# Causal masks of the 512- and 384-key score units moved from TensorE products into VectorE's maximum

### Which function is being tuned?

```python
# x: (8, 512, 256); 16 heads of 16
xn = layernorm(x)
q, k, v = split(xn @ w_qkv.T)
scores = einsum('bqhd,bkhd->bhqk', q, k) * SCALE
scores = scores + (1.0 - tril(ones((t, t)))) * -10000.0
attn = softmax(scores, axis=-1)
s = (einsum('bhqk,bkhd->bqhd', attn, v)).reshape(b, t, 256) @ w_out.T
x = x + s * silu(ffn(xn))        # gated ffn, hidden 768
# second layer: a long convolution by FFT, and a mixture of 20 experts, 2 chosen for each row
...
```

### Which lines change?

For the four units of 512 and 384 keys in each group the mask products are gone. VectorE computes each head of such a unit with one operation that adds a row mask (zeros, then the 128 x 128 block) to the scores in PSUM, scales by -1, writes the result back over the scores and takes the minimum: the negated maximum. That is two operations where there was one over both heads, and a small memset before them. The units of 256 and 128 keys stay as they were. The mask lies behind 512 f16 zeros, which also serve as the zeros that were in `nothing`.

```diff
-                        pe.matmul(out, qs[:, hd, P * qt:P * qt + P], ks[:, hd, 0:keys], start=n % a_bank == 0,
-                                  stop=False, skip_group_check=True)
-                    for n in range(len(heads) // a_bank):
+                        last = pe.matmul(out, qs[:, hd, P * qt:P * qt + P], ks[:, hd, 0:keys], start=n % a_bank == 0,
+                                         stop=a_bank == 1, skip_group_check=True)
+                    for n in range(len(heads) // a_bank if a_bank > 1 else 0):
                         diagonal = PS[:, slot + n, 0:keys * a_bank].rearrange("p (a k) -> p a k", a=a_bank)
                         last = pe.matmul(diagonal[:, :, keys - P:keys], ident16[:, :],
-                                         mask16[:, :].unsqueeze(1).to_broadcast([P, a_bank, P]),
+                                         mask_row[:, 2 * C:2 * C + P].unsqueeze(1).to_broadcast([P, a_bank, P]),
                                          start=False, stop=True, skip_group_check=True)
...
-                    _, all_of = scores_of_unit(slot, u)
-                    dve.tensor_reduce(out=Mneg[:, 0, qt, heads[0]:heads[-1] + 1], in_=all_of, op=ALU.max, axis=AX.X,
-                                      negate=True).then_inc(S["maxed"], 1)
+                    places, all_of = scores_of_unit(slot, u)
+                    if keys <= 256:
+                        dve.tensor_reduce(out=Mneg[:, 0, qt, heads[0]:heads[-1] + 1], in_=all_of, op=ALU.max, axis=AX.X,
+                                          negate=True).then_inc(S["maxed"], 1)
+                    else:
+                        dve.memset(idle_m[:, u:u + 1], 0.0)
+                        for j, scores in zip(heads, places):
+                            last = dve.tensor_tensor_reduce(
+                                out=scores, in0=scores, in1=mask_row[:, 2 * C + P - keys:2 * C + P], scale=-1.0,
+                                scalar=1e30, op0=ALU.add, op1=ALU.min, accum_out=Mneg[:, 0, qt, j:j + 1])
+                        last.then_inc(S["maxed"], 1)
```

More of the change, by code:

```diff
@@ L103, in program @@
         chosen = keep("chosen", [P, B, NT, TOPK])
-        nothing = keep("nothing", [P, C])
+        nothing_at = cursor[0]
+        mask_row = keep("mask_row", [P, 2 * C + P], F16)
         tile_col = keep("tile_col", [P, 1])
@@ L110, in program @@
         chf = keep("chf", [P, NT, TOPK])
-        ramp = keep("ramp", [P, P])
+        ramp = keep("ramp", [P, NE])
         onehot_at = cursor[0]
@@ L119, in program @@
         xn2 = keep("xn2", [P, NT, C])
-        masks_at = cursor[0]
         before = keep("before", [P, P], F16)
@@ L123, in program @@
         ident16 = keep("ident16", [P, P], F16)
-        mask16 = keep("mask16", [P, P], F16)
         Wqkv_at = cursor[0]
@@ L177, in program @@
         idle_v = keep("idle_v", [P, 2])
+        idle_m = keep("idle_m", [P, 6])
         idle_a = keep("idle_a", [P, 1])
@@ L265, in program @@
         assert cursor[0] <= early_at + size(mrow.shape, F32) + size(stats.shape, F32)
-        bo2b = at("bo2b", [P, C], masks_at)
+        bo2b = at("bo2b", [P, C], nothing_at)
         cursor[0] = onehot_at
@@ L278, in program, with nothing @@
         PS = ctx.enter_context(nc.psum_tensor("PS", [P, 8, T], F32))
+        def nothing():
+            return mask_row[:, 0:2 * C].bitcast(F32)
         def f(ap):
@@ L667, in stack @@
                     sp.dma_start(f(qs[M0:M0 + 2, GH * g:GH * g + GH, :]),
-                                 nothing[0:2, :].unsqueeze(1).to_broadcast([2, GH * T // C, C])
+                                 nothing()[0:2, :].unsqueeze(1).to_broadcast([2, GH * T // C, C])
                                  ).then_inc(S["stack_in"][g], 16)
@@ L695, in clear_spare @@
                     sp.dma_start(slots_in.rearrange("(e r) d -> r e d", r=CAP)[0:P, :, :],
-                                 nothing[:, :].unsqueeze(1).to_broadcast([P, NE, C])).then_inc(S["spare_clear"], 16)
+                                 nothing()[:, :].unsqueeze(1).to_broadcast([P, NE, C])).then_inc(S["spare_clear"], 16)
                 def load_filter():
@@ L751, in load_weights @@
                     sp.dma_start(bg2b[:, :], bg2.partition_broadcast(P)).then_inc(rest_in, 16)
-                    sp.dma_start(ramp[:, :], ramp_c.partition_broadcast(P)).then_inc(rest_in, 16)
+                    sp.dma_start(ramp[:, :], ramp_c[:, 0:NE].partition_broadcast(P)).then_inc(rest_in, 16)
                     sp.dma_start(tile_col[:, :], ramp_c.rearrange("o p -> p o")).then_inc(rest_in, 16)
@@ L1671, in clear_queries @@
                     dve.memset(f(qs[:, GH * g:GH * g + GH, :]), 0.0).then_inc(q_zero, 1)
-                dve.memset(nothing[:, :], 0.0).then_inc(q_zero, 1)
+                dve.memset(mask_row[:, 0:2 * C], 0.0).then_inc(q_zero, 1)
                 clear_queries(0)
@@ L1774, in _ @@
                 pool.memset(neghalf[:, :], -0.5)
-                pool.memset(mask16[:, :], 0.0).then_inc(w_ms, 1)
+                pool.memset(mask_row[:, 2 * C:2 * C + P], 0.0).then_inc(w_ms, 1)
                 pool.memset(ones16[:, :], 1.0).then_inc(w_ms, 1)
@@ L1779, in _ @@
                                    pattern=[[1, P]], channel_multiplier=-1)
-                pool.affine_select(out=mask16[:, :], in_=mask16[:, :], compare_op=ALU.is_ge, fill=MASK, base=0,
+                pool.affine_select(out=mask_row[:, 2 * C:2 * C + P], in_=mask_row[:, 2 * C:2 * C + P], compare_op=ALU.is_ge, fill=MASK, base=0,
                                    pattern=[[-1, P]], channel_multiplier=1).then_inc(w_ms, 1)
```

### What does the profiler show before the change?

One profiled execution on the slowest core, in us unless ns is written; L12 is line 12 of the kernel. 1 busy time (PEld: TensorE's weight loads), 2 busy tenths in 40 slices (PEclk: granted clock), 3 DMA queues, 4 the chain that ended last, 5 costly groups with the idle time before them and its releaser, 6 DMA issues. The chain is left out here.

```text
span 1064.6 us, 19168 instructions
## 1 busy us (share of the span) xinstructions
PE 957.3 (90%) x5936; PEld 725.3 (68%) x5936; DVE 714.8 (67%) x1459; ACT 483.8 (45%) x888; POOL 343.6 (32%) x610
## 2 busy tenths in 40 slices
PE   1879999999999999999999999964899989999995
PEld 1766776776776776776776766654666778888884
DVE  7556476676676577577576466453475349999997
ACT  1425545545545546546545535551223235444441
POOL 6203313613613613613613533424000063333310
PEclk9988999999998999999998998986999989999999
DMA  5874844644644644644543530295666553333421
GB/s 178 156 164 63 167 172 63 130 149 62 130 148 62 120 158 62 120 158 62 100 159 58 101 113 2 64 366 189 188 210 211 181 169 125 121 123 121 124 65 40
DMA packets 87596, 137.23 MB, mean 129 GB/s; under 512 B 9907, under 2 KB 63347, under 8 KB 85364
## 3 DMA queue, kind: packets, MB, share of 16 engines
q1 hardware_dynamic: 69044, 101.27, 38.8%
q0 software_dynamic: 6144, 16.79, 5.1%
q10 hardware_dynamic: 12352, 18.48, 5.1%
HBM read 79.88 MB, written 55.57 MB: 127 GB/s over the span
## 5 line engine op out<-in xcount | busy, mean ns | idle before, releaser
L1476 DVE TENSOR_REDUCE Mneg<-PS 128x2 f32<-128x1024 f32 (+2 forms) x192 | 195.3, 1043 | 82.2 <-PE PS L972 81.4
L1234 ACT ACTIVATE PT<-PS 128x512 f32<-128x512 f32 (+1 forms) x384 | 173.0, 529 | 133.6 <-PE PS L996 132.2
L996 PE MATMUL PS<-qs,ks 96*128 96x512 f32 (+3 forms) x512 | 121.4, 357 | 10.8 <-DMA qs<-mrow 9.1
L1732 POOL TENSOR_TENSOR idle_p<-neghalf 128x1 f32<-128x1 f32 x128 | 25.2, 197 | 321.0 <-ACT PT L1234 321.0
L968 PE MATMUL PS<-ks,qs 96*128 96x256 f32 (+3 forms) x512 | 124.2, 352 | 3.0 <-issue 2.1
L996 PEld LDWEIGHTS PS<-qs,ks 96*128 96x128 f32 x512 | 88.9, 195 | 46.5 <-issue 17.1
L791 PE MATMUL PS<-xnT,Wgu 128*128 128x512 f32 x384 | 101.6, 405 | 3.0 <-ACT V L1179 2.4
L1909 PE MATMUL PS<-Wes,xbT 128*128 x336 | 98.2, 404 | 3.6 <-issue 2.2
L1738 POOL TENSOR_SCALAR_AFFINE_SELECT PT<-PT 128x256 f32<-128x256 f32 x256 | 100.3, 415 | 0.0
L1010 PE MATMUL PS<-PT,V 128*32 128x512 f32 (+3 forms) x1024 | 90.4, 461 | 4.2 <-POOL PT L1738 3.1
L968 PEld LDWEIGHTS PS<-ks,qs 96*128 96x128 f32 x512 | 78.7, 200 | 14.0 <-issue 10.4
(11 more groups left out here) (229 smaller groups left out, 1671.1 us busy)
## 6 DMA issues: line engine op xcount, KB each, us to landing
qs<-qk_parts SPq DMA_DIRECT2D x96, 128.0 KB
ks<-qk_parts SPq DMA_DIRECT2D x96, 128.0 KB
slots_out<-yb ACTq DMA_DIRECT2D x28, 384.0 KB, 3.2
xb<-slots_in SPq DMA_DIRECT2D x83, 128.0 KB, 2.3
qk_parts<-qhl SPq DMA_DIRECT2D x16, 512.0 KB, 2.9
qk_parts<-khl SPq DMA_DIRECT2D x16, 512.0 KB, 3.1
xn2T_parts<-xn2T SPq DMA_DIRECT2D x8, 1024.0 KB, 4.9
xT<-xn2T_parts ACTq DMA_DIRECT2D x7, 1024.0 KB, 4.9
```

Of the source, the lines that this page charges most:

```text
L996: last = pe.matmul(PS[:, 4 + n, col:col + T - P * kt], ks[:, hd, P * kt:P * kt + P], qs[:, hd, P * kt:T], start=True, stop=True)
L1234: act.activation(PT[:, g % 2, j, 512 * n:512 * n + width], PS[:, 4 + n, 0:width], ACT.Exp, scale=SCALE).then_inc(S["exped"], 1)
L1476: dve.tensor_reduce(out=Mneg[:, 0, qt, heads[0]:heads[-1] + 1], in_=all_of, op=ALU.max, axis=AX.X, negate=True).then_inc(S["maxed"], 1)
```

### How long did it take before?

| | |
|---|---|
| median of 3 executions | 1065.6 us (1060.43 to 1067.54) |
| profiled execution, its own time | 1066.38 us |
| profiled execution, span | 1064.6 us, mean granted clock 0.961 |
| TensorE matmul busy | 957.3 us (90%) |
| TensorE weight load busy | 725.3 us (68%) |
| VectorE busy | 714.8 us (67%) |
| ScalarE busy | 483.8 us (45%) |
| GpSimd busy | 343.6 us (32%) |
| one batch in full flow, 295 to 416 us: TensorE / VectorE busy | 116.14 / 83.88 us of 121 |
| row maxima on VectorE (L1476), 192 | 195.3 us, mean 1043 ns; 82.2 us idle before them, 81.4 of it for the mask products (L972) |
| mask products on TensorE (L972), 352 | 64.7 us, mean 259 ns |

### What did the forecast say?

It took TensorE and VectorE to share the path in the attention stages; 13 us off TensorE and 20 us onto VectorE left a gain of about 0.1 us a group, 3 us over 32 groups: 1063 us, between 1049 and 1080.

### Did it help?

New time over old: 1.0027, so close to no change.

| | before | with the change |
|---|---|---|
| median, 42 executions each | 1066.34 us (1060.43 to 1071.37) | 1069.74 us (1064.0 to 1074.28) |
| ratio of after to before | | 1.0027, 95% interval 1.0014 to 1.0041 |
| span profiled, mean granted clock | 1064.6 us, 0.961 | 1072.5 us, 0.944 |
| VectorE busy | 714.8 us | 736.0 us |

The account below looks back on a forecast made before the run.

Parts of the forecast that it names:

- What bounds: In the attention stages TensorE sets the pace with VectorE's maxima close behind, so the two engines share the path.
- The removed term: Mask products of four units in each of 32 groups leave TensorE: 128 pairs at about 0.10 us, 13 us in all.
- The added term: VectorE's maxima of the 512- and 384-key units get dearer: 0.63 us a group, 20 us in all.
- The net of a group: In each attention group, a gain of about 0.1 us, 0.4 at best, a loss of about 0.5 at worst.
- The sum over 32 groups: Over all attention groups of the kernel, the gains of the groups add up to 3 us.
- The prediction's worst case: VectorE's new operation some 0.1 us dearer, its chain over a microsecond longer a group, TensorE standing at the maxima: about 1078 us.
- the 1% that it held likeliest: For the whole kernel, a time within 1% of the kernel before, given a chance of 0.43.

### Why was the prediction wrong?

**The main cause.** The change did save time on TensorE, and TensorE's clock took it back. With the mask products left out and VectorE's reductions as they were (their maxima then unmasked), the kernel took 1049.1 us where the kernel before took 1063.4 (ratio 0.986); with VectorE's new operation and all mask products kept it took 1071.1 us (1.0061). Multiplied, the two would give 0.992. Both together gave 1.0027: 1.1%, some 11 us, more. About 3 us of the 11 are plain waiting: a batch of the loop wholly at 2.4 GHz took 78.4 us with the products left out, 80.4 with the new operation, and 79.4 with both, where 79.8 before and the sum of the two effects would give 79.0 (an estimate, over eight batches). The other 8 us are the half clock: the mean granted clock was 0.965 and 0.960 in the two halves, 0.964 in the kernel before beside them, and 0.950 in the whole change.

The half clock has one new place. A group of four heads has six units of scores, and TensorE may start the fourth only when the maxima of the second are taken. Without the mask products, and with dearer maxima, it stands there 0.5 to 0.6 us in the second group of each batch. In three of the first six batches of the profile the clock fell from 2.4 to 1.2 GHz 0.8 to 2.6 us behind the end of this stand, for 10.2 to 13.7 us; in the profiles of the kernel before and of the two halves no half-clock stretch of these batches starts there: all start some 5 us later, at the end of the second group, and last 6.8 us. With this gap alone filled by seven idle products none starts there either, the clock was 0.960, and the ratio fell to 0.9951 (0.9964 if its longest execution, of 1069.8 us, is counted in). So 7 to 8 us are the work of this one stand, and at least 3 by the outer ends of the two intervals.

**What bounds (right, at another place).** The prediction had both engines share the path in the attention stages. The trace after shows TensorE waiting for the maxima where it had not: 0.52 us at the fourth unit of the second group, and 0.34 us at the weights of the fifth in the third. But the prediction looked for the delay at the end of a group, where TensorE transposes the maxima, 0.1 to 0.5 us later than before. That wait did not grow: in the second group of a full-clock batch it was 0.71 us before and 0.71 us after.

**The removed term (right).** It put a pair of mask products at 0.10 us, 13 us in all. Removed alone they gave 1.3 to 1.4 us in each full-clock batch and 14.3 us in the kernel, 1049.1 us for 1063.4.

**The added term (right in size).** It put VectorE's addition at 20 us. VectorE's busy time rose from 714.8 to 736.0 us, 21.2 us. The operation itself took 719 and 586 ns, with 140 ns for the read of the accumulator, for the 688 and 554 ns taken from another operation; the overlap of successive ones made up for that. The Trainium skill says in "VectorE: DVE Perf Modes", section "Two Vector instructions with no wait between them", that an operation with an accumulator output is two instructions; the trace agrees, with 190 such reads beside 191 operations in 150 to 640 us.

**The net of a group (right in size, by other waits).** It forecast a gain of 0.1 us a group. A full-clock batch of four groups went from 79.8 to 79.4 us, which is that. It is partly luck: the waits that took back the rest are those between the units, and not the one at the end of the group for which it had reckoned.

**The sum over 32 groups (the step that failed).** "The sum over 32 groups is a gain of 3 us" took the clock as given: the effect of a new stand on TensorE's clock was put at nothing, without a reason. A gain at full speed was multiplied by 32, while two of the first six batches before had already spent part of their time at 1.2 GHz; the profile of before had a mean clock of 0.961, and dips in the loop. The runs showed 6 to 7 us in that term's place by the medians (3.4 us slower for 3 us faster), and some 10 us in the profiled pair. In these two profiles, the first six batches after the first residual sum took 483.5 us before and 491.3 us with the change; at full clock they would have shrunk by some 2 us, so the half clock, 44 us of it for 14, took back 10. With the stand filled, the 3 us did come: 1061.0 us for 1064.3 in the kernel before beside it. The prediction's worst case was named for another reason, an operation 0.1 us dearer, which did not come true. The measured 1069.7 us lay inside its range, which was wide, and within the 1% that it held likeliest, but on the other side of no change.

**What the clock costs.** Over the 44 executions of the changed kernel whose clock is known, those at 0.953 or more took at most 1067.4 us and those at 0.945 or less took 1071.2 to 1074.3. The Trainium skill's "TensorE: Matmul & The Clock Gate", section "HAM oscillation — how this bites in real kernels", tells of a kernel whose waits drop TensorE to the half clock in every iteration of its loop. The trace agrees in kind: with one wait of 1.05 us added to the kernel before, all of the first six batches of the loop had a stretch at half clock and the time rose from 1064.3 to 1105.9 us. The page's example waits for DMA; here it was VectorE.

**What stays open.** Why only some of the batches with the same stand fall to the half clock is not explained by these runs: two batches of the profile with stands of 0.52 and 0.55 us there kept 2.4 GHz, one with 0.48 us did not. Nor is why the clock falls in some batches, in the kernel before too, at the end of the second group, where TensorE of the kernel before stands 0.71 us in every batch. Nor is how the added cost divides between the 512- and the 384-key units, and whether the fifth unit's wait adds to the half clock: kernels with the change for one of the two sizes alone took 1087.6 and 1094.3 us, since VectorE stalled 5.5 to 6.0 us at four of the loop's turns in them, for a reason that was not found and that the whole change does not have.

### What carries over to other kernels?

Work taken off a nearly full TensorE counts only if nothing new makes TensorE stand. Ask of each such change where TensorE will wait next, and read the granted clock of each turn of the loop, not only the mean. Half a microsecond of standing can cost nearly ten times its length: a batch whose clock fell behind a stand of 0.57 us took 84.4 us, one whose clock held took 79.4. Where the stand cannot be removed, a few idle products in it may give that back, as they did here. If two halves of a change give 0.986 and 1.006 and the whole gives 1.003, look for what only their sum brings about.

### What did the runs show of the hardware?

- One stand of TensorE of 1.05 us, with another of 0.62 us 2.4 us ahead of it, was followed by some 17 us at 1.2 GHz, in which TensorE was busy 16.6 of 16.7 us.
- With seven f16 products of 128 columns, idle for the result, put into a stand of half a microsecond in each batch but the first, the kernel took 1061.0 us; without them its ratio of 1.0027 would be 1067 us beside the same kernel before. In the profile's six batches the half-clock stretches that began behind that stand, up to 13.7 us long, were gone, and those that were left lasted 6.8 us.
- Two kernels with 1715 VectorE instructions lost 5.5 to 6.0 us at four turns of the loop before VectorE's first operation behind the residual sum, with 49 and 50 packets on an instruction queue, where one with 1971 instructions and 31 packets lost nothing. That this is the loading of VectorE's code is a guess that no run tests.
